# Moving two pairs of value products behind the exchange in the cross-attention steps of a perceiver block

## The edit

In the steps with late queries or value rows, pairs 0 and 1 of the value products are issued behind the exchange, together with pairs 2 to 5, and the exchange itself is issued behind the late queries or value rows. Steps 8 and 15 keep their order. In step 0 nothing moves. No instruction is added or left out.

```diff
-                if n:
+                filled_up = n in LATE or n in VALUE
+                if n and not filled_up:
                     values(n - 1, 0, 2)
-                exchange(n)
                 if n == 0:
+                    exchange(n)
                     late_transposes()
                 if n in LATE:
                     late_queries(*LATE[n])
                 if n in VALUE:
                     value_rows(VALUE[n])
                 if n:
+                    exchange(n)
+                    if filled_up:
+                        values(n - 1, 0, 2)
                     values(n - 1, 2, KH)
```

## The computation

```python
z = cross_attn(x, context, Wq2, Wk2, Wv2)
#   Q = x @ Wq;  K, V = context @ Wk, context @ Wv
#   energy = einsum('bqd,bkd->bqk', Q, K)
#   lengths = sum(energy[:, 0] != 0);  keys past the length get -inf
#   score = softmax(energy / sqrt(DK));  z = einsum('bqk,bkd->bqd', score, V)
x = layer_norm(x + z, ln2_g, ln2_b)
```

## Where the time went without the edit

| what | value |
|---|---|
| device time, median of 3 | 1015.85 us (1015.83 to 1023.59) |
| span of the profiled execution | 1015.2 us |
| PE busy | 996.6 us (98%) |
| DVE / ScalarE (ACT) busy | 618.2 us (61%) / 397.7 us (39%) |
| chain that ended last | PE 87%, DVE 8% |
| granted TensorE clock, 140 to 358 us | 1.00 |
| DMA share and rate, 261.9 to 278.4 us | 1.01, 401 GB/s |
| first score product (L611) of steps 9, 10, 11 | 245.05, 261.50, 277.96 us |
| step 13: first score product, issue of the columns of step 15 | 310.88, 317.09 us |
| step 15: first score product | 343.79 us |

### Its profile

The page is one execution under the profiler, slowest core; times in us unless marked ns, Lnnn a source line. Parts: engine busy times, 40 slices in busy tenths (PEclk is TensorE's granted clock), DMA queues, the critical chain, the costliest instruction groups (busy, mean ns, idle before and its releaser), DMA issues.

```text
span 1015.2 us, 14027 instructions
## 1 busy us (share of the span) xinstructions
PE 996.6 (98%) x5188; PEld 761.7 (75%) x5188; DVE 618.2 (61%) x1191; ACT 397.7 (39%) x638; POOL 210.7 (21%) x188
## 2 busy tenths in 40 slices
PE   7999999999999999999999999999999999999998
PEld 4886444444454558878888888898999999999997
DVE  6268443445656565896466766677666666656666
ACT  2332211213111143355667542534544544445441
POOL 2053400002000036454422124720000000000051
PEclk9999999999999999999999998999999999999999
DMA  9809589999999922023311100885664656645443
GB/s 290 316 1 389 242 341 422 406 410 396 411 390 408 375 81 82 1 86 112 109 46 34 32 2 6 303 264 174 183 196 139 204 168 184 186 154 181 153 143 135
DMA packets 45511, 206.91 MB, mean 204 GB/s; under 512 B 5536, under 2 KB 16032, under 8 KB 41232
## 3 DMA queue, kind: packets, MB, share of 16 engines
q1 hardware_dynamic: 40256, 187.95, 51.4%
q0 software_dynamic: 5200, 18.22, 5.1%
HBM read 190.04 MB, written 16.12 MB: 203 GB/s over the span
## 4 chain that ended last, share of the span: by engine, by line
PE 87%; DVE 8%; issue 1%; ACT 1%; DMA 1%; SPq 0%; POOL 0%; ACTq 0%; DVEq 0%
PE ps L476 28%; PE ps L892 20%; PE ps L908 10%; PE ps L640 9%; PE ps L611 8%; PE ps L470 1%; PE ps L588 1%; PE ps L621 1%; DVE stats L1278 1%; PE ps L644 1%; PE ps L933 1%; ACT w L1203 1%; PE ps L802 1%; DMA xr<-in_x 1%; PE ps L522 1%
## 5 line engine op out<-in xcount | busy, mean ns | idle before, releaser
L892 PE MATMUL ps<-x,w 128*128 128x320 f32 x1536 | 235.3, 309 | 2.2 <-DVE x L1861 1.1
L892 PEld LDWEIGHTS ps<-x,w 128*128 128x128 f32 x1536 | 230.0, 188 | 7.6 <-DVE w L1802 1.4
L1802 DVE TENSOR_TENSOR w<-big,w 128x1536 fp32r<-128x1536 f32 x64 | 112.4, 1758 | 80.7 <-ACT w L1203 80.1
L908 PE MATMUL ps<-w,hsplit 128*128 128x512 f32 x512 | 128.8, 393 | 0.0
L1203 ACT CAST w<-big 128x1536 fp32r<-128x1536 f32 x64 | 94.4, 1479 | 29.5 <-PE ps L908 29.5
L908 PEld LDWEIGHTS ps<-w,hsplit 128*128 128x128 f32 x512 | 93.3, 188 | 16.5
L611 PE MATMUL ps<-big 128*64 128x512 f32 (+2 forms) x512 | 98.2, 499 | 0.6 <-DVE s_stat L1458 0.6
L476 PE MATMUL ps<-xcT,u 128*128 128x512 f32 x432 | 98.2, 389 | 0.0
L476 PEld LDWEIGHTS ps<-xcT,u 128*128 128x128 f32 x432 | 81.0, 188 | 17.1 <-DVE xcT L1590 0.2
L640 PE MATMUL ps<-big 128*64 128x512 f32 x384 | 89.5, 599 | 2.1 <-DVE big L1437 0.5
L1232 ACT CAST hsplit<-big 128x320 fp32r<-128x320 f32 x64 | 29.4, 460 | 136.1 <-DVE big L1834 134.3
(11 more groups left out here) (337 smaller groups left out, 1528.6 us busy)
## 6 DMA issues: line engine op xcount, KB each, us to landing
big<-in_ctxT SPq DMA_DIRECT2D x16, 3202.0 KB, 16.6
big<-in_ctx SPq DMA_DIRECT2D x16, 3072.0 KB
big<-in_w_units SPq DMA_DIRECT2D x64, 768.0 KB, 4.3
big<-in_dense_units SPq DMA_DIRECT2D x41, 256.0 KB, 2.7
xs<-big POOLq DMA_DIRECT2D x1, 5120.0 KB, 17.4
big<-in_gate_units SPq DMA_DIRECT2D x12, 384.0 KB, 2.9
hr<-xs SPq DMA_DIRECT2D x28, 160.0 KB, 5.5
ys<-big POOLq DMA_DIRECT2D x7, 512.0 KB, 3.3
```

The costliest lines, as they stand in the source:

```text
L892: mm = nc.tensor.matmul(ps[:, 2 * part + f % 2, 0:SLOTS], wsplit[f % RING][w][:, c:c + P], xsplit[j][x][:, d, :], start=(d == 0 and w + x ...
L908: mm = nc.tensor.matmul(ps[:, 4 + s, :], x, w, start=(f == 0 and k == 0), stop=(f == FC - 1 and k == len(terms) - 1))
L1802: V.tensor_tensor(wsplit[f % RING][1][:], wraw[f % RING], wsplit[f % RING][0][:].bitcast(F32), ALU.subtract).then_inc(w_low, 1)
```

## Expected

PE was taken to bound the cross-attention steps; savings of 2.1 + 0.25 + 1.5 + 0.8, or 4.65 us, less 0.4 us for context loads, gave 1011.6 us as likeliest, range 1010.2 to 1014.2.

## Measured

Run time stayed within half a per cent, down by 0.38%.

| | before | after |
|---|---|---|
| device time, median of 18 runs each | 1016.95 us | 1013.73 us |
| ratio after / before | | 0.9962, 95% interval 0.9948 to 0.9975 |
| span of the profiled execution | 1015.2 us | 1011.2 us |
| first score product to the transposes of the next stage (L483 x16) | 113.03 to 386.39, 273.36 us | 112.91 to 381.84, 268.93 us |
| a late-query step (scores to scores) | 15.32 us | 14.73 us |

By the ratio the kernel is 3.9 us faster (2.5 to 5.3), and the medians lie 3.2 us apart. In the two profiled executions the stage that was changed is 4.43 us shorter, and the rest of the kernel is the same but for 0.6 us.

A forecast was written before the change was run, and what follows sets the result against it.

The forecast's parts named there:

- That PE sets the pace before: Cross-attention steps: PE is busy almost without a gap, so a step is the sum of distances between PE starts.
- That the later exchange stays hidden: Value-row steps: exchange moves back 0.8 us, DVE's shift ends near 258.5, still 3 us before the next scores.
- The joints, 4.65 us foretold: Cross-attention: fewer joints save about 0.35 us per value-row step, 0.25 per late-query and last step, 0.8 in step 1.
- three joints: Value-row step: 0.27 us after the output transposes, 0.12 between value products at the exchange, 0.09 after the last row product.
- a joint of that size again: Value-row step: behind the last row product the exchange will now pay a joint of about 0.09 us.
- The 0.27 us called mostly a wait: Value-row step, output transposes to first value product: 0.74 us against 0.47 at pace, mostly waiting for DVE's probabilities copy.
- The give-back, 0.4 us foretold: Context loads on full DMA queues: 3.5 us of slack meets over 4 us of savings, so 0.4 us taken off.
- The strongest way to the other side: Queues fall behind by more than the slack, PE stands before scores with cold buffers in several steps: 1017 us.

The follow-up runs named there:

- the one with smaller weights: Kernel after with the four value-row weight units loaded in step 7 cut to 64 of 512 columns; one run 1011.22 us, stage 269.71 us.
- the old order with light columns: Kernel before, loading only two of four 128-feature parts of the context columns from sequence 2 on; 1017.88 us, ratio 0.9987.

## Looking back

### Why the prediction was right, with two of its terms wrong

The forecast was 4.25 us less, within 1%; measured are 3.9 us less by the ratio (2.5 to 5.3), and 4.0 between the profiled executions. What happened is larger on both sides. In the stage, from the first score product to the transposes that follow cross-attention, PE needs 9.24 us less for the same products, and 4.81 us of that is given back in waits for context that DMA brings. The main cause of the outcome is this pair. With only half of each sequence's context columns loaded, the changed order took the stage from 273.36 to 264.12 us and PE waited for no context; with full loads it reached 268.93; and the old order with halved loads stayed at 273.40.

**That PE sets the pace before: right.** PE waited for no transfer in these steps, and less DMA changed nothing.

**That the later exchange stays hidden: right.** DVE's shift, which needs the exchange and which the next scores need, now ends at 253.36 us, 3.2 us ahead of the next scores at 256.55, where 3 were foretold.

**The joints, 4.65 us foretold: half of what they are.** A joint is the extra time where whole-array and half-array products follow each other. A step with late queries gave 0.59 us for 0.25 foretold, a step with value rows 0.67 for 0.35, step 1 gave 1.07 for 0.8, the last step 0.45 for 0.25: 9.1 us in all (6 x 0.59 + 6 x 0.67 + 1.07 + 0.45), against 9.24 measured over the stage with halved columns.

The failing step was to take three joints at the sizes that the old order showed and to let the exchange pay one of them back. In a value-row step the gap between the output transposes and what follows was to shrink by 0.27 us; it shrank by 0.38 (0.74 to 0.36). The value products in one piece were to save 0.12; they saved 0.15 (5.35 to 5.20). Behind the last row product 0.09 was saved as foretold (0.32 to 0.23), but the exchange was to pay a joint of that size again, and it got shorter instead (0.47 to 0.43 from its start to what follows). In a late-query step the gap shrank by 0.23 (0.67 to 0.44), the query products by 0.17 (1.89 to 1.72), which no term had, the exchange by 0.04 and the value products by 0.15.

With the values behind the queries but parted by the exchange, a late-query step kept just 0.24 of its 0.59 us and a value-row step about 0.35 of its 0.67. So over half of the gain of the one, and about half of the other's, is that the exchange no longer parts half-array products.

**The 0.27 us called mostly a wait: nearly right.** This is the part of the old gap ahead of the value products that was put down to DVE's copy of the probabilities. With that copy 0.27 us shorter in the old order, the gap fell by 0.21 us in value-row steps and 0.14 in late-query steps, to 0.53 in both, with the copy done before the products began.

The Trainium skill, in "TensorEngine Tiling (Array Packing)", section Key Properties, says that a change of tiling mode drains TensorE. The traces agree as far as the joints go: in a late-query step the same products cost 0.35 us more when the exchange stands within the half-array products. What share of it is a drain and what share the weight load, no run here shows.

**The give-back, 0.4 us foretold: 4.8 measured.** The forecast had the cause and the slack right: columns came 3.4 us ahead of their use. It had set this slack against the savings once, at the last sequence, and with savings half their size. In fact the queues were already full (DMA share 0.99 to 1.02 from 150 to 330 us), so that earlier issues brought earlier landings by only 1.2 to 1.7 us. Unhindered, with halved columns, the new order reaches the scores of sequence 10 at 143.11 us from the first score product, 5.4 us sooner than before (148.47), while their columns, at full size, came 1.4 us sooner (143.6 for 145.0). The slack was used up at that point, and from there on each step could save only what the stream let it. Steps 9 to 14 took 98.35 us (240.23 to 338.58), where six free ones take 94.64 with halved columns. That is 3.7 us. The rest, 1.1 us, is the wait for rows in step 15: 1.5 us more than the usual gap, less 0.37 for scores that were quicker there.

The rate says the same. An estimate from the sizes of the transfers: a step reads 3202 KB of columns and as much of rows (a KB is 1024 bytes here), 6.56 million bytes in all. At the 404 GB/s measured from 235 to 330 us that takes 16.2 us. A value-row step took 16.46 us before and could take 15.78, so about a quarter of a microsecond was free in each, and the rest had to come out of the slack. At the 412 GB/s measured from 150 to 220 us it takes 15.9 us, more than a late-query step in either order (15.32 and 14.73). So the stream fell behind in those steps even before: from the columns of sequence 4 to those of 9 the time from issue to landing grew from 13.2 to 16.8 us, and after the change from 13.6 to 19.6.

The time came out by luck: one term was 4.6 us too small (9.24 less 4.65) and the other 4.4 us too small (4.81 less 0.4), with opposite signs. The strongest way to the other side was a stream that falls behind by more than the slack, with PE standing before the scores in several steps, at 1017 us. That condition came true in six steps. Its price did not, as the waits took back 4.81 us of 9.24 and not all. The granted clock stayed at 1.00 from 112 to 350 us in both kernels, the level of 2.4 GHz, so it has no part in this.

### What to carry to other kernels

When two engines are both nearly full, price a saving on one against the landing time of the other, step by step: list when each transfer lands and when its reader begins, because slack there is the most that can be saved before the bound changes hands. Then divide the bytes of a step by the measured rate: a step cannot stay shorter than that for long. Count both sides of every change between whole-array and half-array products and put tiny whole-array products beside large ones. A time that comes out as forecast does not show that its terms did; check the terms in the trace.

### What the runs showed of the hardware

In stretches of 20 us from 150 to 330 us the DMA share was 0.99 to 1.02 at 395 to 415 GB/s in both orders, with reads of 3202 KB for the columns and 3072 and 130 KB for the rows. The Trainium skill, in "Perfetto Trace Analysis", section Roofline, puts the ceiling of the 16 DMA engines near 435 GB/s; the rate of these stretches lay 5 to 9% below it.

The stream is not exactly repeatable. In two executions with the same loads ahead of them, the kernel after and the one with smaller weights, the columns of sequence 9 landed at 124.8 and 126.3 us from the first score product, 1.2% apart, which is enough to move a stage that waits for them. How much of that is the chip, which was another one in the second than in the other experiments, is not shown.

A wait also breaks an overlap. When nothing holds them back, the first score products start beside the last, single-half value products (240.22 and 240.23 us), and the scores then take 6.11 us to the transposes; after a wait they take 5.74. So a delay of 0.54 us (256.01 to 256.55) cost only 0.17 us.

The time behind the stage can vary more than this: it was 628.8 us in the profiled execution of before and 634.2 in that of the old order with light columns, at mean granted clocks of 0.997 and 0.990, with stages of 273.36 and 273.40 us. For a change inside one stage, the length of the stage between two fixed instructions is the sharper measure.
